# An attention stage on one Trainium2 core: another bank pair for the transposed scores, and elementwise work moved from VectorE to GpSimd and ScalarE

## The chip, the core and the metric

The kernel is one program on one core of a Trainium2 chip. The metric is device microseconds (us) from one launch to its end, lower being better. A core has TensorE (PE, with its weight loads as PEld), VectorE (DVE), ScalarE (ACT), GpSimd (POOL) and the queue engine SyncE (SP). Each of them takes its own instructions in order; they meet at semaphores only. PSUM has eight banks here, each 128 partitions by 512 float32.

## The reference, cut to what matters

Two layers, each a gated cross attention and a gated mixture of experts, on `x` of 4 x 256 tokens by 256. The change lies in the second attention, which stands between the first layer's experts and the second layer's:

```python
x = x + tanh(g_ffn[0]) * L0_ffn(layernorm(x))                 # 32 experts, 4 per token
# second cross attention, on x of (4, 256, 256) and ctx of (4, 256, 64)
q = layernorm(x).reshape(B, S, 8, 4, 8).transpose(0, 2, 3, 1, 4)   # 8 kv heads of 4 query heads of width 8
k = v = ctx.reshape(B, S, 8, 8).transpose(0, 2, 1, 3)
scores = einsum('bkgsd,bktd->bkgst', q, k) / sqrt(8)
out = einsum('bkgst,bktd->bkgsd', softmax(scores), v)
x = x + tanh(g_xattn[1]) * out.transpose(0, 3, 1, 2, 4).reshape(B, S, 256)
x = x + tanh(g_ffn[1]) * L1_ffn(layernorm(x))                 # shared part and 32 experts, 6 per token
```

## The kernel before

The 1024 tokens stand as eight tiles of 128 (`NT`), two to each of the four batches (`NB`). The first layer's experts leave each token's four results in memory (`ys_d`). For a tile `n`, `gather(n)` fetches them by four indirect DMAs that GpSimd issues, into `yk[:, n % 2]`, and `combine(n)` adds them, weighted, into `x[:, n]` (four dependent VectorE instructions). A gather of tile `n` waits until tile `n - 2` is combined, since they share a buffer. Layer norm of a pair of tiles is `ln_stats` (VectorE), `ln_rstd` (a power on GpSimd) and `ln_apply` (VectorE). `q_split(n)` then splits the tile into a rounded part, a rest and a copy, in `q_tok`, which lies over `k_tok` and bears that name in the profile. TensorE transposes it (`q_flip(u)`, two for each tile), and ScalarE stores it to `qS` (`q_save`).

The attention runs over 64 steps (`NSTEP`), 16 to a batch, 4 to a quarter; a quarter is two kv heads. For each step:

- `s_mm` (L1038) makes two blocks ("units") of scores with queries as rows, and `unit_max` (L1507) takes their row maxima. These run two quarters ahead of the rest. There are 128 units, on banks 0 to 2 in turn. After eight units `max_flip` transposes the maxima, `save_max` (L1515) writes them negated to `neg_mT`, and SyncE copies them by DMA into row 24 of `qS`, so that the next matmul subtracts them.
- `st_mm` (L1064) makes the transposed scores of the step in banks 4 and 5, ScalarE takes their exponentials into `ex` (L670), three buffers, and `av_mm` (L1084) multiplies those with the values `v1`. The bank of the products alternates between 6 and 7 from quarter to quarter.
- At the end of a quarter `save_oq` stores the products, `o_flip` transposes them, and `add_o` divides by the sums and adds to `x` (L1522, L1524, L1528). Bank 3 is shared by the transposes `q_flip`, `max_flip` and `o_flip`; each waits in `bank3_free` until the earlier users have been read.

The order is written out by hand in a loop over the steps on each engine. Tables say at which step a pair of tiles is combined and normed (`STATS_AT`: pair 1 at step 0, pair 2 at step 6, pair 3 at step 22), scaled (`APPLY_AT`: steps 1, 8, 24), split (`SPLIT_AT`: steps 1, 3, 13, 17, 29, 33) and transposed (`QFLIP_AT`: steps 2, 3, 5, 7, 15, 17, 19, 21, 31, 33, 35, 37). Pair 0 is done ahead of the loop. GpSimd's loop issues the gathers of tiles 4 and 5 at steps 2 and 3, of 6 and 7 at 18 and 19; since GpSimd waits there only for data, it runs ahead of the steps. From step 52 on the layer norm and the router of the next layer are woven in.

## Time and profile before

| | us |
|---|---|
| median of three runs | 716.64 (712.05 to 720.57) |
| the profiled execution, its own time | 715.75 |
| its span, first to last instruction | 713.9 |
| PE busy in the span | 577.5 (81%) |
| DVE busy | 423.8 (59%) |
| ACT busy | 217.0 (30%) |
| POOL busy | 138.3 (19%) |

A row of the profile gives an instruction's line in the kernel, its engine and its operands, "out<-in". In a group of instructions the count comes first, then busy time and the mean in ns, and then the idle time of the engine just before them with what ended it. In the timeline a row has its start, its length, and in brackets the idle time ahead of it. An idle time that ended by "remote" was ended by something that the profile doesn't name. "PEclk" is the clock granted to TensorE, 1.00 for 2.4 GHz and 0.50 for 1.2 GHz. TensorE's instructions overlap, so that lengths of neighbours can't be summed; starts can be compared. The stage in question goes from about 304 us to 496 us.

### The profile page before, as it was taken

Reading aid. Unit: us, or ns where it says so; the run is one execution under the profiler, and the core shown is the slowest. Engines: PE = TensorE matmul, PEld = TensorE weight load, DVE = VectorE, ACT = ScalarE, POOL = GpSimd, SP = SyncE. Lnnn points to the kernel's source line nnn. Section 1 sums busy time; section 2 is a strip of 40 time slices with the busy share of each in tenths; the row PEclk is TensorE's granted clock in tenths of the full one; section 3 lists DMA queues with packets and bytes.
Section 4 is the critical chain, followed back from the end, with each engine's and each line's share of the span. In section 5 each row is a group of like instructions: output and inputs, shape, how many; then the busy total and the mean of one; then the engine's idle time right before and its main releaser. Section 6 shows DMA issues by size and latency. Waiting matters only on the chain.

```text
span 713.9 us, 11375 instructions
## 1 busy us (share of the span) xinstructions
PE 577.5 (81%) x3663; PEld 450.3 (63%) x3663; DVE 423.8 (59%) x1037; ACT 217.0 (30%) x427; POOL 138.3 (19%) x132
## 2 busy tenths in 40 slices
PE   5765103999999999907778979886899999999997
PEld 3454002888888888705344435443678998899996
DVE  4852500333233332337775899977658888888887
ACT  2644001333333333301243647655411111111110
POOL 1210673000000000064421000011312222233220
PEclk9855555999999999955555889997879999999999
DMA  9999223233233233132201000000034444444432
GB/s 329 429 398 367 74 104 103 77 97 94 89 97 96 90 93 97 57 96 59 56 28 38 2 2 3 2 3 15 19 96 143 141 146 139 134 132 132 132 132 88
DMA packets 43875, 79.07 MB, mean 111 GB/s; under 512 B 5659, under 2 KB 32443, under 8 KB 43068
## 3 DMA queue, kind: packets, MB, share of 16 engines
q1 hardware_dynamic: 30876, 60.92, 25.1%
q10 hardware_dynamic: 9888, 9.24, 3.8%
q0 software_dynamic: 3072, 8.39, 3.7%
q8 instruction: 24, 0.39, 0.2%
q14 instruction: 15, 0.12, 0.1%
HBM read 56.51 MB, written 21.89 MB: 110 GB/s over the span
## 4 chain that ended last, share of the span: by engine, by line
PE 67%; DVE 14%; issue 9%; ACT 4%; DMA 2%; another core or an unknown queue 1%; POOL 1%; SPq 0%; DVEq 0%; ACTq 0%
PE psum L919 13%; PE psum L947 13%; PE psum L707 9%; PE psum L868 8%; PE psum L861 6%; PE psum L887 4%; PE psum L889 4%; PE psum L1064 3%; PE psum L1084 3%; ACT ex L670 3%; DVE row_max L1507 2%; DVE x L1389 2%; PE psum L1038 2%; DMA router<-in_router 1%
## 5 line engine op out<-in xcount | busy, mean ns | idle before, releaser
L1507 DVE TENSOR_REDUCE row_max<-psum 128x2 f32<-128x512 f32 x128 | 81.4, 683 | 17.6 <-PE psum L1038 17.0
L670 ACT ACTIVATE ex<-psum 128x1024 f32<-128x1024 f32 x64 | 65.6, 1024 | 63.1 <-PE psum L1064 53.2
L367 POOL TENSOR_TENSOR w_lo<-w_raw,w_hi 128x512 fp32r<-128x512 f32 x34 | 53.2, 1566 | 151.9 <-ACT w_hi L512 151.9
L1368 DVE TENSOR_TENSOR act<-gated,psum 128x96 f32<-128x96 f32 x63 | 16.0, 254 | 92.0 <-ACT gated L611 92.0
L402 POOL DMA_INDIRECT yk<-ys_scratch,slot_of x32 | 31.5, 984 | 198.7 <-DMA ys_scratch<-yb 189.6
L512 ACT ACTIVATE w_hi<-w_raw 128x512 fp32r<-128x512 f32 x34 | 21.5, 632 | 157.2 <-PE psum L947 157.2
L1378 DVE COPY actT<-psum 128x256 f32<-128x256 f32 x63 | 26.8, 425 | 70.4 <-PE psum L707 70.4
L868 PE MATMUL psum<-w_c,xTb 128*128 x252 | 65.7, 384 | 0.0
L707 PE MATMUL psum<-ident,xg 128*128 128x128 f32 x126 | 24.6, 280 | 43.8 <-DMA xg<-xs_scratch 43.8
L707 PE MATMUL psum<-ident,k_tok 128*128 128x128 f32 x128 | 29.0, 390 | 34.8 <-DVE k_tok L1501 20.7
L1459 DVE SCALAR_TENSOR_TENSOR product<-psum,cwB 128x512 f32<-128x512 f32 x64 | 44.3, 692 | 20.6 <-PE psum L919 18.4
L1038 PE MATMUL psum<-kS,qS 32*128 32x256 f32 x256 | 43.5, 362 | 13.3 <-DVE row_max L1507 12.9
L861 PE MATMUL psum<-w_e,xTb 128*128 x252 | 53.7, 336 | 0.3 <-issue 0.3
L707 PEld LDWEIGHTS psum<-ident,k_tok 128*128 128x128 f32 x128 | 21.5, 200 | 45.8 <-DVE k_tok L1501 22.0
L1084 PE MATMUL psum<-ex,v 128*32 128x256 f32 x512 | 49.3, 463 | 0.5 <-ACT ex L670 0.5
L707 PEld LDWEIGHTS psum<-ident,xg 128*128 128x128 f32 x126 | 17.7, 142 | 50.8 <-issue 44.4
L947 PEld LDWEIGHTS psum<-w_hi,act_hi 128*128 128x128 f32 x272 | 42.8, 195 | 8.8 <-issue 2.5
L611 ACT ACTIVATE gated<-psum 128x224 f32<-128x224 f32 x63 | 22.5, 358 | 84.0 <-PE psum L868 84.0
L919 PE MATMUL psum<-xT_hi,w_hi 128*128 128x512 f32 x136 | 47.1, 428 | 0.9 <-POOL w_lo L367 0.9
L1064 PE MATMUL psum<-qS,kS 32*128 32x256 f32 x256 | 37.6, 376 | 10.8 <-ACT ex L670 10.4
L868 PEld LDWEIGHTS psum<-w_c,xTb 128*128 128x128 f32 x252 | 43.6, 193 | 3.4
L1466 DVE TENSOR_TENSOR act_lo<-product,act_hi 128x512 fp32r<-128x512 f32 x64 | 44.3, 692 | 2.2
(197 smaller groups left out, 1142.0 us busy)
## 6 DMA issues: line engine op xcount, KB each, us to landing
cwB<-cw_scratch SPq DMA_DIRECT2D x31, 512.0 KB, 4.0
w_e<-in_we SPq DMA_DIRECT2D x4, 2560.0 KB, 22.6
w_raw<-in_w SPq DMA_DIRECT2D x34, 256.0 KB, 3.9
xs_scratch<-yb ACTq DMA_DIRECT2D x1, 8064.0 KB, 69.4
xg<-xs_scratch SPq DMA_DIRECT2D x63, 128.0 KB, 2.3
ys_scratch<-yb SPq DMA_DIRECT2D x63, 128.0 KB, 1.7
w_c<-in_wc SPq DMA_DIRECT2D x2, 3072.0 KB, 25.9
out_x<-x SPq DMA_DIRECT2D x4, 256.0 KB, 2.4
```

What stands on the lines that cost most here:

```text
L367: pool.tensor_tensor(w_lo[:, slot, :], w_raw[:, slot, :], w_hi[:, slot, :].bitcast(F32), ALU.subtract).then_inc(wlo_done, 1)
L670: sc.activation(ex[:, step % 3], psum[:, 4:6, :].rearrange("p g (j s) -> p (g j) s", j=2), ACT.Exp, scale=SCORE_SCALE).then_inc(exp_done, 1)
L707: ins = pe.transpose(out, src, ident[0:n, 0:n])
L861: pe.matmul(to, xTb[:, b % 2, k], w_e[:, bass.ds(e0 + 2 * INTER0 * k, 2 * INTER0)], start=(k == 0), stop=(k == KC - 1), skip_group_check=True)
L868: last = pe.matmul(to, xTb[:, b % 2, k], w_c[:, bass.ds(c0 + 2 * P * k, 2 * P)], start=(k == 0), stop=(k == KC - 1), skip_group_check=True)
L919: last = pe.matmul(bank[h], wp[:, slot, D + k * P:D + (k + 1) * P], xp[:, k, h * HALF:(h + 1) * HALF], start=(m == 0), stop=(m == 5))
L947: last = pe.matmul(bank[4 + n // 2][:, (n % 2) * D:(n % 2 + 1) * D], ap[:, h, tt * P:(tt + 1) * P], wp[:, slot, 0:D], start=first and n % ...
L1038: last = pe.matmul(bank[gs % 3][:, jj * S:(jj + 1) * S], qS[32 * g:32 * g + 32, j, (2 * b + st) * P:(2 * b + st + 1) * P], kS[32 * g:32 * ...
L1064: last = pe.matmul(bank[4 + gi][:, jj * S:(jj + 1) * S], kS[32 * g:32 * g + 32, j, b * S + tc * P:b * S + (tc + 1) * P], qS[32 * g:32 * g ...
L1084: last = pe.matmul(bank[6 + qi % 2][at:at + QW, gp * S:(gp + 1) * S], v1[:, 2 * b + tc, 2 * q + jj], ex[:, step % 3, 2 * gi + jj, :], star ...
L1459: ve.scalar_tensor_tensor(gated, bank[h], 0.0, w, ALU.max, ALU.mult).then_inc(gated_done, 1)
L1507: ve.tensor_reduce(row_max[:, 2 * b + st, 2 * jp:2 * jp + 2, g], bank[gs % 3].rearrange("p (j t) -> p j t", j=2), AX.X, ALU.max).then_inc( ...
```

## The change

Seven things, all in the second attention:

1. The transposed scores alternate between banks 2, 3 and banks 4, 5 from step to step. `st_mm` stands a step earlier in TensorE's order, and waits for the exponentials of two steps before.
2. To make room, the score units have two banks (0 and 1) instead of three, the products have bank 6 alone, and the transposes share bank 7.
3. `combine`, for pairs 1 to 3, goes to GpSimd: four multiplications and four additions for each tile, where VectorE had four fused instructions. Pair 0 stays.
4. `ln_apply` of those pairs and `q_split` of all eight tiles go to GpSimd.
5. The sum of the output into `x` goes to GpSimd; the factor tanh(g) is multiplied into `v1` once instead.
6. `save_max` goes from VectorE to ScalarE.
7. The second unit of scores of a step is issued behind `av_mm` instead of ahead of it. `logits_flip` uses banks 1 and 2 for its two halves.

```diff
+            def combine(n):
+                pool.wait_ge(yk_in[n % 2], 16 * TOP0 * (n // 2 + 1))
+                for k in range(TOP0):
+                    y = yk[:, n % 2, k]
+                    pool.tensor_tensor(y, y, weight_of[:, n, k:k + 1].broadcast_to([P, D]), ALU.mult).then_inc(pool_chain, 1)
+                adds[0] += TOP0
+                for k in range(TOP0):
+                    pool.wait_ge(pool_chain, 1 + adds[0])
+                    ins = pool.tensor_tensor(x[:, n], yk[:, n % 2, k], x[:, n], ALU.add)
+                    if k == TOP0 - 1:
+                        ins.then_inc(x_done[1], 1)
+                    else:
+                        ins.then_inc(pool_chain, 1)
+                        adds[0] += 1
+            def ln_apply(b):
+                for n in (2 * b, 2 * b + 1):
+                    pool.wait_ge(rstd_ready, 7 + b)
+                    pool.tensor_scalar(xn[:, n], x[:, n], mv[:, n, 0:1], rstd[:, n:n + 1],
+                                       ALU.subtract, ALU.mult).then_inc(xn_ready, 1)
+            def add_o(qi):
+                pool.wait_ge(ot_read, qi + 1)
+                pool.tensor_tensor(xs, o_tok[:].rearrange("p s i d -> p s (i d)"), xs, ALU.add).then_inc(o_added, 1)
...
             ln_rstd(6, (0, 1))
+            q_split(0)
+            q_split(1)
             gather(2)
             gather(3)
-            ln_rstd(7, (2, 3))
             for step in range(NSTEP):
+                if step in STATS_AT:
+                    nb = STATS_AT[step]
+                    combine(2 * nb)
+                    combine(2 * nb + 1)
+                    ln_rstd(6 + nb, (2 * nb, 2 * nb + 1))
+                if step in APPLY_AT:
+                    ln_apply(APPLY_AT[step])
+                if step in SPLIT_AT:
+                    q_split(SPLIT_AT[step])
                 if step in (2, 3):
                     gather(step + 2)
                 if step in (18, 19):
                     gather(step - 12)
+                if step % 4 == 2 and step > 4:
+                    add_o(step // 4 - 1)
...
+            def save_max(mq):
+                sc.wait_ge(mT_ready, mq + 1)
+                sc.activation(neg_mT[:, mq % 2], bank[7][0:QH, 0:S], ACT.Copy, scale=-1.0).then_inc(mT_saved, 1)
...
-                sc.activation(ex[:, step % 3], psum[:, 4:6, :].rearrange("p g (j s) -> p (g j) s", j=2), ACT.Exp,
+                sc.activation(ex[:, step % 3], psum[:, 2 + 2 * (step % 2):4 + 2 * (step % 2), :].rearrange("p g (j s) -> p (g j) s", j=2), ACT.Exp,
...
-                if step:
-                    pe.wait_ge(exp_done, step)
+                if step >= 2:
+                    pe.wait_ge(exp_done, step - 1)
...
-                if step % 4 == 0 and qi >= 2:
-                    pe.wait_ge(oq_saved, qi - 1)
+                if step % 4 == 0 and qi:
+                    pe.wait_ge(oq_saved, qi)
...
                 if st in STATS_AT:
-                    combine(2 * STATS_AT[st])
-                    combine(2 * STATS_AT[st] + 1)
                     ve.wait_ge(x_done[1], 2 * STATS_AT[st] + 2)
                     ln_stats(pair_of(STATS_AT[st]))
```

Three places show the order of instructions. The first is GpSimd from the gathers of tiles 0 and 1 up to the power of step 6, before. `yk<-ys_scratch` with x8 is two gathers, `v` is `v1`:

```order
L402 DMA yk<-ys_scratch,slot_of 128x256 x8
L409 MEMSET v 128x64x23
L410 MEMSET v 128x64
L411 TENSOR_TENSOR v<-ctx_hi,ctx_lo 128x64x8
L362 TENSOR_TENSOR rstd<-var,half_pow 128x2
L402 DMA yk<-ys_scratch,slot_of 128x256 x8
L362 TENSOR_TENSOR rstd<-var,half_pow 128x2
L402 DMA yk<-ys_scratch,slot_of 128x256 x8
L362 TENSOR_TENSOR rstd<-var,half_pow 128x2
```

On the same engine now, the piece from the gathers of tiles 2 and 3 (steps 0 to 3, where L421 and L425 are the multiplications and additions of `combine`, L436 is `ln_apply`, L446 to L449 `q_split`):

```order
L403 DMA yk<-ys_scratch,slot_of 128x256 x8
L421 TENSOR_TENSOR yk<-yk,weight_of 128x256 x4
L425 TENSOR_TENSOR x<-yk,x 128x256 x4
L421 TENSOR_TENSOR yk<-yk,weight_of 128x256 x4
L425 TENSOR_TENSOR x<-yk,x 128x256 x4
L363 TENSOR_TENSOR rstd<-var,half_pow 128x2
L436 TENSOR_SCALAR xn<-x,mv,rstd 128x256 x2
L446 CAST k_tok<-xn 128x32x8
L448 TENSOR_TENSOR k_tok<-xn,k_tok 128x32x8
L449 COPY k_tok<-k_tok 128x32x8
L403 DMA yk<-ys_scratch,slot_of 128x256 x4
L446 CAST k_tok<-xn 128x32x8
```

Behind every pair's gathers there now stand sixteen instructions of `combine`, and the gathers of the next pair have the scaling and the splits ahead of them.

GpSimd's steps 18 to 22 now, where L456 is the sum of a quarter into `x`:

```order
L403 DMA yk<-ys_scratch,slot_of 128x256 x4
L456 TENSOR_TENSOR x<-o_tok,x 128x2x64
L403 DMA yk<-ys_scratch,slot_of 128x256 x4
L421 TENSOR_TENSOR yk<-yk,weight_of 128x256 x4
L425 TENSOR_TENSOR x<-yk,x 128x256 x4
L421 TENSOR_TENSOR yk<-yk,weight_of 128x256 x4
L425 TENSOR_TENSOR x<-yk,x 128x256 x4
L363 TENSOR_TENSOR rstd<-var,half_pow 128x2
```

Between the gathers of tiles 6 and 7 there is now an instruction that waits for VectorE's step 18.

TensorE over two steps of a quarter without `q_flip`, from the flip of the maxima to that of the output, before (the flips are `ident,row_max` for the maxima and `ident,oq` for the output):

```order
L707 MATMUL psum<-ident,row_max 8x128 x2
L1064 MATMUL psum<-qS,kS 128x256 x4
L1038 MATMUL psum<-kS,qS 128x256 x4
L1084 MATMUL psum<-ex,v 32x256 x4
L1064 MATMUL psum<-qS,kS 128x256 x4
L1038 MATMUL psum<-kS,qS 128x256 x4
L1084 MATMUL psum<-ex,v 32x256 x4
L707 MATMUL psum<-ident,oq 128x2x64 x4
```

and now:

```order
L776 MATMUL psum<-ident,row_max 8x128 x2
L1133 MATMUL psum<-qS,kS 128x256 x4
L1107 MATMUL psum<-kS,qS 128x256 x2
L1153 MATMUL psum<-ex,v 32x256 x4
L1107 MATMUL psum<-kS,qS 128x256 x2
L1133 MATMUL psum<-qS,kS 128x256 x4
L1107 MATMUL psum<-kS,qS 128x256 x2
L1153 MATMUL psum<-ex,v 32x256 x4
L1107 MATMUL psum<-kS,qS 128x256 x2
L776 MATMUL psum<-ident,oq 128x2x64 x4
```

The four matmuls of two units are parted by `av_mm`, and `st_mm` (L1133) now belongs to the step after. The instructions are the same in kind and number.

ScalarE in those quarters now (`neg_mT` is `save_max`); before, the row of `neg_mT` was absent and `oq` stood one exponential later:

```order
L737 ACTIVATE ex<-psum 128x1024 x4
L727 ACTIVATE neg_mT<-psum 8x256
L703 ACTIVATE oq<-psum 128x512
L737 ACTIVATE ex<-psum 128x1024 x4
L727 ACTIVATE neg_mT<-psum 8x256
```

## Rows read from the trace of the kernel before

**Rows 1.** The page's second part: TensorE's granted clock in 40 slices of 17.8 us

```profile
PEclk9855555999999999955555889997879999999999
```

**Rows 2.** Busy time in four stretches; behind the engines: PEclk, DMA share, GB/s

```profile
382.00:398.00 16.00, 15.91 (x112) 7.84 (x110) 10.73 (x22) 7.23 (x8) 0.00 (x0) 0.50 0.01 2
398.00:410.00 12.00, 10.74 (x121) 5.99 (x120) 10.26 (x23) 8.69 (x12) 0.00 (x0) 1.00 0.01 2
410.00:418.00 8.00, 3.74 (x29) 1.51 (x28) 7.10 (x18) 1.53 (x2) 0.72 (x1) 0.60 0.00 0
420.00:468.00 48.00, 43.21 (x496) 23.68 (x493) 44.08 (x93) 33.22 (x40) 0.34 (x1) 1.00 0.01 3
```

**Rows 3.** Groups by line of the attention, 318 to 501 us, VectorE

```profile
L1507 DVE TENSOR_REDUCE row_max<-psum 128x2 f32<-128x512 f32 x128 | 81.4, 683 | 17.6 <-PE psum L1038 17.0 <-remote 0.5
...
L1389 DVE SCALAR_TENSOR_TENSOR x<-yk,weight_of,x 128x256 f32<-128x256 f32 x27 | 12.8, 483 | 0.8
...
L1515 DVE TENSOR_SCALAR neg_mT<-psum 8x256 fp32r<-8x256 f32 x16 | 6.5, 406 | 4.8 <-PE psum L707 2.6 <-remote 2.2
```

**Rows 4.** Groups of GpSimd in the whole span, by shape

```profile
L367 POOL TENSOR_TENSOR w_lo<-w_raw,w_hi 128x512 fp32r<-128x512 f32 x34 | 53.2, 1566 | 151.9 <-ACT w_hi L512 151.9
L402 POOL DMA_INDIRECT yk<-ys_scratch,slot_of x32 | 31.5, 984 | 198.7 <-DMA ys_scratch<-yb 189.6 <-issue 9.1
...
L435 POOL TENSOR_TENSOR act_lo<-nonlin,act_hi 128x512 fp32r<-128x512 f32 x4 | 5.1, 1273 | 8.4 <-ACT act_hi L661 8.4
...
L385 POOL TENSOR_TENSOR neg_mr<-neg_mr,rstd 128x2 f32<-128x2 f32 x3 | 0.8, 279 | 0.2
L354 POOL MEMSET yb<- 128x256 f32 x1 | 0.3, 312 | 0.3 <-POOLq L1644 0.3
```

**Rows 5.** Timeline around 320 us: last gather issue, its combination, first split

```profile
313.78 0.95 POOL L402 DMA_INDIRECT yk<-ys_scratch,slot_of  x1 [0.31 <-issue]
316.53 2.70 DVE L1389 SCALAR_TENSOR_TENSOR x<-yk,weight_of,x 128x256 f32<-128x256 f32 x4 [2.90 <-DMA yk<-ys_scratch,slot_of]
...
322.00 0.29 DVE L1498 CAST k_tok<-xn 128x256 fp32r<-128x256 f32 x1
322.32 0.43 DVE L1500 TENSOR_TENSOR k_tok<-xn,k_tok 128x256 f32<-128x256 f32 x1
```

**Rows 6.** Timeline: combinations at steps 0, 6 and 22, a power, next maxima

```profile
339.70 3.98 DVE L1389 SCALAR_TENSOR_TENSOR x<-yk,weight_of,x 128x256 f32<-128x256 f32 x8
...
345.04 0.72 POOL L362 TENSOR_TENSOR rstd<-var,half_pow 128x2 f32<-128x2 f32 x1 [13.46 <-DVE var L1171]
...
362.82 4.00 DVE L1389 SCALAR_TENSOR_TENSOR x<-yk,weight_of,x 128x256 f32<-128x256 f32 x8
...
408.32 4.00 DVE L1389 SCALAR_TENSOR_TENSOR x<-yk,weight_of,x 128x256 f32<-128x256 f32 x8
...
413.50 2.48 DVE L1507 TENSOR_REDUCE row_max<-psum 128x2 f32<-128x512 f32 x4
```

**Rows 7.** Timeline of ScalarE: exponentials of steps 11, 31, 39 and 43

```profile
380.49 1.02 ACT L670 ACTIVATE ex<-psum 128x1024 f32<-128x1024 f32 x1 [5.42 <-remote]
...
427.61 1.02 ACT L670 ACTIVATE ex<-psum 128x1024 f32<-128x1024 f32 x1 [0.77 <-PE psum L1064]
...
442.52 1.02 ACT L670 ACTIVATE ex<-psum 128x1024 f32<-128x1024 f32 x1 [0.59 <-PE psum L1064]
...
449.25 1.02 ACT L670 ACTIVATE ex<-psum 128x1024 f32<-128x1024 f32 x1 [0.76 <-PE psum L1064]
```

**Rows 8.** Timeline of TensorE at full clock: pieces of a step and of a quarter

```profile
448.71 0.50 PE L1064 MATMUL psum<-qS,kS 32*128 32x256 f32 x4
449.05 0.40 PE L1038 MATMUL psum<-kS,qS 32*128 32x256 f32 x4
449.38 0.64 PE L1084 MATMUL psum<-ex,v 128*32 128x256 f32 x8
...
451.67 0.38 PE L707 MATMUL psum<-ident,row_max 128*8 128x128 f32 x2
```

More of the change, by code:

```diff
@@ L412, in _ @@
                                ALU.add).then_inc(v_set, 1)
+            adds = [0]
+            def combine(n):
[12 more added lines that the diff above has]
+                        adds[0] += 1
@@ L673, in _ @@
                     q_save(QFLIP_AT[step])
-                if step % 4 == 1 and step > 4:
+                if step % 4 == 0 and step // 4 + 1 < 4 * NB:
+                    save_max(step // 4 + 1)
+                if step % 4 == 0 and step:
                     save_oq(step // 4 - 1)
@@ L812, in logits_flip @@
                 for n in range(4 * h, 4 * h + 4):
-                    flip(bank[2][:, n * E:(n + 1) * E], cwT[:, n * P:(n + 1) * P],
+                    flip(bank[LFBANK[h]][:, n * E:(n + 1) * E], cwT[:, n * P:(n + 1) * P],
                          logits_ready if n % 4 == 3 else None)
@@ L1046, in max_flip @@
                 pe.wait_ge(max_done, 8 * (mq + 1))
-                bank3_free()
+                tray_free()
                 for st in range(2):
-                    flip(bank[3][0:QH, st * P:(st + 1) * P],
+                    flip(bank[7][0:QH, st * P:(st + 1) * P],
                          row_max[:, 2 * b + st, 2 * q:2 * q + 2].rearrange("p j g -> p (j g)"),
@@ L1063, in st_mm @@
                         g, j = 2 * gp + gi, 2 * q + jj
-                        last = pe.matmul(bank[4 + gi][:, jj * S:(jj + 1) * S],
+                        last = pe.matmul(bank[2 + 2 * (step % 2) + gi][:, jj * S:(jj + 1) * S],
                                          kS[32 * g:32 * g + 32, j, b * S + tc * P:b * S + (tc + 1) * P],
@@ L1105, in _ @@
             max_flip(0)
-            for gs in range(8, 15):
+            for gs in range(8, 14):
                 s_mm(gs)
             st_mm(0)
-            for gs in range(15, 16):
-                s_mm(gs)
+            s_mm(14)
+            st_mm(1)
+            s_mm(15)
             for step in range(NSTEP):
                 b, k = step // STEPS, step % STEPS
-                if step:
-                    st_mm(step)
+                if step and step + 1 < NSTEP:
+                    st_mm(step + 1)
                 ahead = 8 * (step // 4 + 2) + 2 * (step % 4)
@@ L1544, in _ @@
                     unit_max(ahead + 1)
-                if st % 4 == 0 and st // 4 + 1 < 4 * NB:
-                    save_max(st // 4 + 1)
                 if st % 4 == 2 and st > 4:
```

86 lines of the change are left out of this document (40 added, 46 removed).

## The prediction

> **What bounds the kernel now.** I read the strip of the granted clock first, then a table of stretches, then VectorE's groups by line, then the timelines. The strip [rows 1] has a run of fives from 300 us on: the whole first part of the attention runs with TensorE at 1.2 GHz. The table [rows 2] gives the rest. From 382 to 398 TensorE is never idle (15.91 of 16 us) and its clock is 0.50, so it is the bound; 112 matmuls go through in 16 us, 7.0 for each us. From 420 to 468 it is at full clock, with 496 matmuls in 48 us, 10.3 for each us, and busy for 43.21 us; VectorE is busy for 44.08. Neither has much room there. Between them come stops: VectorE combines a pair of tiles for 4.0 us and norms it for 1.2 more at steps 0, 6 and 22, TensorE soon lacks banks for scores, and all wait (at step 22 the maxima go on at 413.50, 5.18 us after the combination began [rows 6]). After the last one TensorE is at 0.60 of its clock on average for 8 us [rows 2]. Once, at step 11, ScalarE waits 5.42 us for something that the trace doesn't name [rows 7], while GpSimd issues the gathers of tiles 6 and 7.
>
> A quarter without q flips takes 449.25 - 442.52 = 6.73 us; the two before it took (442.52 - 427.61) / 2 = 7.46 each [rows 7], 1.86 us a step. At the low clock a step costs 1.75 x 10.3 / 7.0 = 2.6 us.
>
> **What the change takes from VectorE.** Six tiles' combinations at 4 x 0.48 us are 11.6 us, sixteen `save_max` at 0.41 are 6.5 [rows 3], eight splits at two copies of 0.29 and a subtraction of 0.43 are 8 [rows 5]. With the scalings and the sums into `x` that is about 34 us of busy time. Little of it lies where only VectorE is late, so it is no gain as such. What counts is when GpSimd delivers.
>
> **GpSimd's prices.** The trace has no two-input float32 instruction of 128 x 256 there. The nearest are 128 x 512 at 1.273 us (alone) and 1.566 (beside a busy VectorE), and 128 x 2 at 0.279 with one input on the way [rows 4]. Between 0.28 and 1.27 by width, 256 columns give 0.77; half of 1.27 is 0.64. I take 0.73. Bounds: 0.64, and 0.90 if the ratio 1.566 / 1.273 holds here too. Below them, and unlikely, is the price of a one-input fill of 128 x 256, 0.31 [rows 4]. For one-input copies and the scaling I take 0.5, between 0.31 and 0.73. So a split costs 0.5 + 0.73 + 0.5 = 1.8 with its waits, against 1.0. A pair's combination is 16 x 0.73 and some 0.3 of waits, 12.0 us, against 4.0; bounds 10.2 and 14.4.
>
> The Trainium skill (GPSIMD Engine Reference, Elementwise side by side) counts about 2.6 cycles for each element of a two-input instruction on GpSimd against about 1 on VectorE. By its figure and 1.2 GHz, 256 columns would be an estimated 0.55 us and dispatch, and sixteen of them some 10 to 11 us.
>
> **The start.** The splits of tiles 0 and 1 stand on GpSimd between the power and the gathers of tiles 2 and 3. The first split begins at 322.0 as before [rows 5]. TensorE gets each tile about 0.8 to 1.8 us later: 1.0 us late at the first scores. The scaling of `v1` lies ahead, in time in which GpSimd waits for the power's input: nothing. The gathers begin at 322.0 + 3.6 + 0.2 = 325.8. A gather instruction costs 0.98 + 9.1/31 = 1.28 us [rows 4], eight 10.2: they are issued at 336.0. A gather has landed 316.53 - 313.78 - 0.95 = 1.8 us after its last issue [rows 5], which is hidden behind the first tile's combination. Sixteen instructions end at 348.0, and with the statistics (1.2 us) VectorE goes on at 349.2. Before it did so at 339.70 + 5.2 = 344.9 [rows 6]. **Step 0: 4.3 us late**, the first 1.0 contained in it.
>
> **Step 6.** From 349.2 GpSimd has, in order: power 0.7, two scalings 1.0, split 1.8 (352.7), gather of tile 4 5.1 (357.8), split 1.8 (359.6), gather of tile 5 5.1 (364.7), combination 12.0 (376.7). Plus statistics, VectorE goes on at 377.9; before at 362.82 + 5.2 = 368.0 [rows 6]. VectorE and TensorE get there early enough: before they took 17.9 us from the one point to the other, so they arrive by about 367 and wait. **Step 6: 9.9 us late.** No work covers this wait, since the score banks are full after one step.
>
> **Steps 6 to 22.** Before, 408.32 - 368.0 = 40.3 us with the stop of 5.4 in them. Now the gathers of tiles 6 and 7 are no longer there (they stand behind the sums of steps 14 and 18), so I take that stop as gone; otherwise 5 us more. TensorE works without a gap from 378.3, and before such a stretch lasted 16 us (382 to 398) until the clock rose [rows 2]. In 16 us at 2.6 pass six steps, up to 12; ten more at 1.8 to 1.86 give 412.5 against 408.3: 4 us late at this point.
>
> **Step 22.** Step 18 of VectorE is four steps before, 405.1; GpSimd's sum ends at 405.6, gather of tile 7 at 410.7, combination at 422.7, and VectorE goes on at 423.9 instead of 413.50. **Step 22: 10.4 us late.** This hangs on the order alone: the gather of tile 7 waits for a sum of step 18, four steps or 7.4 us are ahead, and 17 us of GpSimd's work are in them. TensorE is idle for 11 us instead of 4, and starts at the low clock again. Before it got back after some 4 us, in the earlier place after 16. At 2.6 for 1.8 a third of that time is lost: between 0 and 4 us more than before; I take 1, nearer to the same place.
>
> **Steps 22 to 63.** Here the two bank pairs should help: TensorE no longer waits for the exponential of the step before. What is late next? From the starts in [rows 8]: transposed scores 0.34, two units 0.33, products 0.57, flip of the maxima 0.37, flip of the output 0.6; a quarter is 4 x 1.24 + 1.0 = 5.9 us of TensorE. ScalarE's new order adds two waits: `save_max` stands behind the exponential of step 4m and waits for TensorE's flip, issued 1.65 us into that step. Then come 0.4 and `oq` 0.5, and TensorE's products of step 4m, 2.2 us in, wait for `oq` until 2.55, since they have one bank. The exponential of step 4m + 1 is queued behind both and ends at 3.55, and TensorE wants it at 3.3. That is 0.35 + 0.3, so 6.6 us a quarter, against 6.73. With q flips both ways give about 7.5. TensorE's busy share, 43.21 of 48, caps the gain at a tenth, 5 to 7 us over these steps. I take -2, between -6 and +2.
>
> **The end.** GpSimd's last sum now stands ahead of `w_low(0, 0)`, a 1.27 us instruction [rows 4], that the next layer's first matmuls wait for: +0.5.
>
> **The sum.** 10.4 + 1 - 2 + 0.5 = +9.9. Against the profiled execution, 715.75 us, that is 725.7; the median of the runs lies 0.9 above that execution, so **726**.
>
> **Rivals.**
> - *Same.* GpSimd at 0.64, with copies at 0.31: combinations 1.8 us shorter and splits about 0.9 in all sooner at the start. Steps 0, 6 and 22 come 2.7, 5 to 6 and 7.5 us earlier, so 2.9 late at step 22; with the caps of the later steps used in part, 716 to 723. The low bound is half of a measured row, which speaks for it. 0.27.
> - *Dear.* 0.9 for each of GpSimd's instructions, because VectorE's maxima run beside them: 2.4 us more in each combination, 7 in sum, and the low clock stays longer, 3: 733 to 740. VectorE is stopped for most of each combination, and that speaks against it. 0.15. The Trainium skill (GPSIMD Engine Reference, Specifications) says GpSimd shares its interfaces to the memory with VectorE, with contention where VectorE's instruction has two such inputs; here VectorE mostly reads PSUM.
> - *Faster.* GpSimd does float32 at 128 x 256 at the price of the fill, 0.31 to 0.4, so that a pair takes 6 us. It decides from where a combination fits into the four steps ahead, about 0.4 for each instruction. Then steps 0, 6 and 22 lose nothing, the 5.4 us stop is gone, TensorE is dense sooner, and the later steps give up to 6: 700 to 708. Against it are both 128 x 512 rows. 0.1.
> - *It doesn't do what it says.* The stop at step 11 returns with the gathers elsewhere (+3 to +5), within the forecast's range.
>
> Forecast, 720 to 733, has 0.48. A measurement of this kernel, whose runs differ by 1.2%, tells about 1% from no change, 709.5 to 723.8. From the cases: faster 0.11, same 0.28, slower 0.61. The range for 8 in 10, 713 to 738, takes in the cheap and the dear price.
>
> **What the new profile would show.** Right: VectorE idle for about 7 to 10 us ahead of its statistics at steps 0, 6 and 22, ended by GpSimd's last addition; `x<-yk` on GpSimd at about 0.7; quarters of 6.5 to 6.8 us at full clock from 430 on, with ScalarE waiting for a flip ahead of `neg_mT` once a quarter; fives in the clock up to about 395 and again after 424. Wrong: additions below 0.45 us; quarters below 6.2; the clock at full before step 6; or gathers that land late and stop the maxima by themselves.

## The result, and the profile after

| | before | after |
|---|---|---|
| median of ten runs each on the same chip | 716.81 us (712.05 to 729.29) | 769.09 us (767.27 to 775.71) |
| ratio, with its 95% interval | | 1.0765 (1.0715 to 1.0816) |
| profiled execution, its own time | 715.75 | 772.45 |
| its span | 713.9 | 770.6 |

The forecast was 726 us, with a range of 713 to 738. The sign was right; the loss is 52 us instead of 9. (Some executions of any kernel here come out some per cent slower; they are left out of every ratio but stand in the medians and ranges, so where the two differ the ratio counts.)

The page of the kernel after, busy time and then the granted clock in 40 slices of 19.3 us. The first line answers to the table of before, the second to [rows 1]:

```profile
PE 642.9 (83%) x3663; PEld 485.1 (63%) x3663; DVE 398.4 (52%) x951; ACT 218.2 (28%) x443; POOL 197.2 (26%) x227
...
PEclk9955556999999999555555555556889999999999
```

VectorE has 25 us less to do and GpSimd 59 more, about as meant. But TensorE is busy for 65 us more with the same instructions, and the strip says why: from the stage's begin on it has eleven fives in a row and a six, where [rows 1] has five fives. Stretches of the stage (columns as in [rows 2]: PE, PEld, DVE, ACT, POOL, then the clock):

```profile
386.00:423.00 37.00, 37.00 (x218) 19.98 (x216) 17.30 (x29) 15.38 (x21) 11.50 (x17) 0.50 0.08 24
436.00:486.00 50.00, 49.46 (x282) 26.93 (x282) 23.48 (x40) 19.78 (x27) 7.67 (x13) 0.50 0.01 2
486.00:520.00 34.00, 34.00 (x220) 17.74 (x217) 17.91 (x31) 14.12 (x18) 1.37 (x3) 0.50 0.00 1
530.00:545.00 15.00, 13.78 (x119) 6.77 (x117) 9.95 (x32) 9.33 (x14) 1.72 (x3) 0.82 0.01 2
```

In the first and the third TensorE isn't idle for one moment, for 37 and 34 us, and stays at 1.2 GHz. The clock rises at about 535 us, when the score units are over; it had been low since about 338 us. Matmuls go through at 6.5 a us (220 in 34), where [rows 2] has 10.3.

GpSimd's sum of each quarter into `x` marks the quarters:

```profile
486.29 0.45 POOL L456 TENSOR_TENSOR x<-o_tok,x 128x128 f32<-128x128 f32 x1 [13.89 <-DVE o_tok L1577]
497.53 0.46 POOL L456 TENSOR_TENSOR x<-o_tok,x 128x128 f32<-128x128 f32 x1 [10.79 <-DVE o_tok L1577]
508.77 0.46 POOL L456 TENSOR_TENSOR x<-o_tok,x 128x128 f32<-128x128 f32 x1 [10.78 <-DVE o_tok L1577]
520.01 0.46 POOL L456 TENSOR_TENSOR x<-o_tok,x 128x128 f32<-128x128 f32 x1 [10.79 <-DVE o_tok L1577]
```

A quarter takes 11.24 us; in [rows 7] it is 6.73. The powers of steps 0, 6 and 22 on GpSimd stand right behind the stops. After:

```profile
310.57 0.99 POOL L403 DMA_INDIRECT yk<-ys_scratch,slot_of  x1 [188.99 <-DMA ys_scratch<-yb]
...
353.38 0.73 POOL L363 TENSOR_TENSOR rstd<-var,half_pow 128x2 f32<-128x2 f32 x1 [1.35 <-DVE var L1242]
...
382.08 0.73 POOL L363 TENSOR_TENSOR rstd<-var,half_pow 128x2 f32<-128x2 f32 x1 [1.35 <-DVE var L1242]
...
435.88 0.73 POOL L363 TENSOR_TENSOR rstd<-var,half_pow 128x2 f32<-128x2 f32 x1 [1.35 <-DVE var L1242]
```

The rows of before that answer to these, beside the first power in [rows 6]:

```profile
304.97 0.98 POOL L402 DMA_INDIRECT yk<-ys_scratch,slot_of  x1 [189.59 <-DMA ys_scratch<-yb]
...
368.18 0.72 POOL L362 TENSOR_TENSOR rstd<-var,half_pow 128x2 f32<-128x2 f32 x1 [12.09 <-DVE var L1171]
413.68 0.72 POOL L362 TENSOR_TENSOR rstd<-var,half_pow 128x2 f32<-128x2 f32 x1 [34.53 <-DVE var L1171]
```

The stage itself began 5.60 us later in the execution after (310.57 - 304.97). Nothing of the change lies ahead of it, and over all profiles of this study that first gather begins between 304.97 and 313.51, so this is put to the executions. Then the difference of the two spans, 56.7 us, parts as follows: 5.6 so; at step 0, 353.38 - 345.04 - 5.60 = 2.7 late; at step 6, 8.3; at step 22, 16.6; and behind step 22, (770.6 - 435.88) - (713.9 - 413.68) = 34.5. The sum 5.6 + 16.6 + 34.5 is 56.7. **Most of the loss lies where GpSimd has next to nothing to do.**

GpSimd's groups of the stage, by shape, as in [rows 4]:

```profile
L425 POOL TENSOR_TENSOR x<-yk,x 128x256 f32<-128x256 f32 x24 | 17.4, 726 | 1.9
L421 POOL TENSOR_TENSOR yk<-yk,weight_of 128x256 f32<-128x256 f32 x24 | 14.0, 617 | 0.1
L436 POOL TENSOR_SCALAR xn<-x,mv,rstd 128x256 f32<-128x256 f32 x6 | 7.3, 1219 | 0.1
...
L446 POOL CAST k_tok<-xn 128x256 fp32r<-128x256 f32 x8 | 3.3, 413 | 0.5 <-DVE xn L1248 0.5
L449 POOL COPY k_tok<-k_tok 128x256 f32<-128x256 f32 x8 | 3.2, 397 | 0.0
```

An addition costs 0.726 us, which is the 0.73 that was taken; a scaling 1.22 instead of 0.5. The waits of the stage that VectorE's statistics have for GpSimd, total, count and longest:

```profile
DVE bn L1234 <- POOL x L425: 11.7, 3, 6.5
```

### The profile page after: what moved, and what is told of

Its sections match the earlier page's. It is cut to its first block, busy times and chain, and to the rows that moved or that the text cites. A ratio compares the mean times of both kernels' runs of the same rounds, so it can differ in the third digit from the quotient of the medians.

```text
span 770.6 us, 11418 instructions
## 1 busy us (share of the span) xinstructions
PE 642.9 (83%) x3663; PEld 485.1 (63%) x3663; DVE 398.4 (52%) x951; ACT 218.2 (28%) x443; POOL 197.2 (26%) x227
## 4 chain that ended last, share of the span: by engine, by line
PE 71%; POOL 9%; issue 8%; DVE 8%; DMA 2%; ACT 2%; SPq 0%; DVEq 0%; POOLq 0%
PE psum L988 12%; PE psum L1016 12%; PE psum L776 9%; PE psum L937 7%; PE psum L1153 6%; PE psum L930 6%; PE psum L1107 5%; PE psum L956 4%; PE psum L958 3%; POOL yk L403 3%; PE psum L1133 3%; POOL x L425 2%; POOL yk L421 2%; DMA router<-in_router 1%; PE psum L861 1%
## 5 line engine op out<-in xcount | busy, mean ns | idle before, releaser
L1566 DVE TENSOR_REDUCE row_max<-psum 128x2 f32<-128x512 f32 x128 | 86.2, 690 | 89.6 <-PE psum L1107 86.5
L1107 PEld LDWEIGHTS psum<-kS,qS 32*128 32x128 f32 x256 | 58.4, 307 | 60.7 <-issue 58.6
L1107 PE MATMUL psum<-kS,qS 32*128 32x256 f32 x256 | 85.7, 470 | 12.2 <-DVE row_max L1566 11.7
L737 ACT ACTIVATE ex<-psum 128x1024 f32<-128x1024 f32 x64 | 63.1, 1013 | 28.4 <-PE psum L1133 28.4
L1153 PE MATMUL psum<-ex,v 128*32 128x256 f32 x512 | 65.5, 604 | 0.4 <-ACT oq L703 0.4
L1133 PE MATMUL psum<-qS,kS 32*128 32x256 f32 x256 | 53.1, 471 | 0.2 <-ACT ex L737 0.2
```

The source lines that it names most:

```text
L737: sc.activation(ex[:, step % 3], psum[:, 2 + 2 * (step % 2):4 + 2 * (step % 2), :].rearrange("p g (j s) -> p (g j) s", j=2), ACT.Exp, scal ...
L1107: last = pe.matmul(bank[gs % 2][:, jj * S:(jj + 1) * S], qS[32 * g:32 * g + 32, j, (2 * b + st) * P:(2 * b + st + 1) * P], kS[32 * g:32 * ...
L1133: last = pe.matmul(bank[2 + 2 * (step % 2) + gi][:, jj * S:(jj + 1) * S], kS[32 * g:32 * g + 32, j, b * S + tc * P:b * S + (tc + 1) * P], ...
L1153: last = pe.matmul(bank[6][at:at + QW, gp * S:(gp + 1) * S], v1[:, 2 * b + tc, 2 * q + jj], ex[:, step % 3, 2 * gi + jj, :], start=(gp == ...
L1566: ve.tensor_reduce(row_max[:, 2 * b + st, 2 * jp:2 * jp + 2, g], bank[gs % 2].rearrange("p (j t) -> p j t", j=2), AX.X, ALU.max).then_inc( ...
```

## The experiments

Ratios are to the kernel before on the same chip.

### Which of the seven things costs it

**Units together again** in the changed kernel (of change 7 the order is undone):

```diff
                 if ahead < 32 * NB:
                     s_mm(ahead)
+                    s_mm(ahead + 1)
                 if step >= 1:
                     av_mm(step - 1)
-                if ahead < 32 * NB:
-                    s_mm(ahead + 1)
```

> The changed kernel, with the two score units of a step issued one behind the other again, ahead of the products, as before the change. Theory O (order): with the units parted TensorE gets through 6.5 matmul records a us at 1.2 GHz instead of 7.0, and so the clock never rose; then it rises here within some 20 us of the stop at step 6, quarters fall from 11.2 to about 6.7 us, and the time is 720 to 735. Theory S (supply): it is GpSimd's late deliveries and the stops that they make which hold the clock down; then 765 to 770. Theory B (banks): two score banks and the transposed scores a step ahead set the pace; 760 to 770.

Measured: 739.4 us, ratio 1.0337 (1.0298 to 1.0376); 24.6 us over before on that chip instead of 52. Its stretches show both clocks:

```profile
425.00:450.00 25.00, 20.79 (x140) 10.83 (x140) 13.79 (x27) 8.39 (x11) 9.21 (x15) 0.50 0.01 2
460.00:500.00 40.00, 36.33 (x389) 20.36 (x388) 32.19 (x66) 26.94 (x38) 3.81 (x7) 1.00 0.01 3
```

At the low clock a quarter takes 9.98 us (432.89 to 442.87 between exponentials), at the full one 7.07 (473.44 to 480.51). So units apart cost 11.24 - 9.98 = 1.26 us a quarter at the same low clock, and the rest of the gain is the clock: it came back at about 410 us, fell in the stop of step 22, and came back again at about 457. The time lies 4 us above the range that theory O gave.

**GpSimd's work back on VectorE**, in the changed kernel (changes 3 to 5 undone):

> The changed kernel, with the combination, the scaling, the split and the sum into x back on VectorE as before; banks, order of TensorE and negated maxima on ScalarE as changed. Theory S: the clock rises as before, 710 to 722. Theory O and B: the stops of step 0, 6 and 22 shrink by some 10 us together, but the clock stays at 1.2 GHz through the attention: 755 to 765.

Measured: 772.23 us, 1.0776 (1.0733 to 1.082). Nothing is won back.

```profile
400.00:500.00 100.00, 95.54 (x552) 51.39 (x552) 54.79 (x108) 40.32 (x55) 0.72 (x1) 0.50 0.01 2
```

TensorE is busy for 95.54 of 100 us at the low clock without any stop by GpSimd. The theory that late supply holds the clock down falls. But the 10 us that shorter stops were to give back even at the low clock did not come either, so the prices of the parts don't simply add.

**The GpSimd part alone**, in the kernel before (changes 3 to 5 done):

> The kernel before, with the combination, the scaling, the split and the sum into x on GpSimd as in the change, all else as before. This is the part that my prediction costed at about +10: 722 to 730 by theories O and B. Theory S: the clock stays low here too, 760 to 770.

Measured: 729.2 us, 1.0187 (1.0138 to 1.0235), some 13 us more than before, where the forecast had 10.4 at step 22. VectorE's statistics wait for GpSimd three times here, 20.2 us in all, the longest 8.8. A quarter at full clock takes 6.74 (exponentials at 460.47 and 467.21), as before: relieving VectorE gives nothing.

**The order of the units alone**, one edit to the kernel before:

```diff
-                    s_mm(ahead + 1)
                 if step >= 1:
                     ...
+                if ahead < 32 * NB:
+                    s_mm(ahead + 1)
```

> The kernel before, with one edit: the second score unit of a step stands behind the products instead of ahead of them. Putting the units together in the changed kernel gave back 30 us. Theory O: the order does it alone, the clock stays at 1.2 GHz here from the start of the attention to its end, 745 to 760. Rival B2 (the order hurts only where there are two score banks and a transposed block a step ahead): 714 to 722.

Measured: 765.53 us, 1.0527 (1.0453 to 1.0602), 37 us for moving two matmuls behind the four of `av_mm`. The kernel before took 728.52 us on this chip, 12 more than in the first comparison.

```profile
382.00:398.00 16.00, 12.78 (x78) 6.75 (x79) 9.19 (x20) 5.29 (x6) 1.89 (x2) 0.50 0.09 26
440.00:520.00 80.00, 80.00 (x480) 42.01 (x478) 45.62 (x90) 32.51 (x37) 0.00 (x0) 0.50 0.01 2
```

Against [rows 2]: in 80 us without a gap 480 matmuls, 6.0 a us, at 1.2 GHz throughout; before, 16 us of such work stood ahead of the full clock. Done alone in the kernel before, and undone alone in the changed one (e1_pairs_together), this edit decides whether the clock comes back: the cause of the loss, shown by itself.

**Banks and maxima alone** (changes 1, 2 and 6 in the kernel before, units together):

> Of the change only the bank pairs, the single product bank and the negated maxima on ScalarE: GpSimd's work is back on VectorE and the units stand together. If the three parts add, this is 769 - 30 - 14 = 725; if the two bank pairs help at all once the clock is free, below 715; if two score banks hold the clock down by themselves, 740 and more.

Measured: 734.86 us against 728.52 of before on that chip. Only two of its four runs count, 726.99 and 731.48, so no interval comes with it, and they don't show a loss. A quarter at full clock takes 7.47 us, longer than the 6.73 of before. ScalarE over one such quarter, and TensorE and VectorE in it:

```profile
470.79 0.37 ACT L669 ACTIVATE neg_mT<-psum 8x256 fp32r<-8x256 f32 x1 [2.25 <-PE psum L718]
471.07 0.57 ACT L645 ACTIVATE oq<-psum 128x512 f32<-128x512 f32 x1
...
475.44 2.63 DVE L1519 TENSOR_REDUCE row_max<-psum 128x2 f32<-128x512 f32 x4
...
476.27 1.06 PE L1049 MATMUL psum<-kS,qS 32*128 32x256 f32 x4 [0.15 <-DVE row_max L1519]
...
478.25 0.37 ACT L669 ACTIVATE neg_mT<-psum 8x256 fp32r<-8x256 f32 x1 [2.25 <-PE psum L718]
```

ScalarE idles for 2.25 us ahead of `neg_mT`, as foretold; but four maxima stand in a row at 475.44, and the two units at 476.27, which take 0.40 elsewhere, take 1.06 since one of two banks has to be read first. To part the two waits, the same kernel with `save_max` on VectorE:

> The kernel with the bank pairs alone, and the negated maxima back on VectorE, so that only the banks and the transposed scores a step ahead differ from before. In the run with the maxima on ScalarE a quarter took 7.47 us at full clock, with ScalarE idle for 2.25 us ahead of the negated maxima and TensorE waiting 0.36 for the stored products. If that wait is what the quarter lost against 6.73, quarters are 6.7 to 6.9 here and the time is 5 us under that run. If it is the two score banks, quarters stay at 7.4 or get longer, since VectorE has 0.4 us more in each.

Measured: 729.2 us against 716.34, 1.0243 (1.0155 to 1.0331). The quarters stay at 7.49 (455.99 to 463.48, 470.95, 478.42). ScalarE's wait is not the reason. From 463.4 to 478.4 us, two quarters, TensorE waits for row maxima, in `s_mm`, and never for the stored products, which speaks for the missing third score bank. No run gave that bank back by itself, so it is not shown. The second pair of banks brings nothing that shows.

**The parts in the traces.** Split as above, by the first gather, the power of step 22 and the end of the span. The order alone, then GpSimd's part alone:

```profile
309.00 0.98 POOL L402 DMA_INDIRECT yk<-ys_scratch,slot_of  x1 [190.23 <-DMA ys_scratch<-yb]
...
431.52 0.72 POOL L362 TENSOR_TENSOR rstd<-var,half_pow 128x2 f32<-128x2 f32 x1 [47.10 <-DVE var L1172]
```

```profile
310.33 0.99 POOL L402 DMA_INDIRECT yk<-ys_scratch,slot_of  x1 [189.82 <-DMA ys_scratch<-yb]
...
423.74 0.73 POOL L362 TENSOR_TENSOR rstd<-var,half_pow 128x2 f32<-128x2 f32 x1 [1.35 <-DVE var L1229]
```

| against the trace of before, us | late at step 22 | more behind it |
|---|---|---|
| the changed kernel | 16.6 | 34.5 |
| order alone (e5, span 764.0) | 13.8 | 32.3 |
| GpSimd's work undone (e2) | 18.7 | 37.8 |
| units together (e1) | 11.7 | 5.1 |
| GpSimd's part alone (e3, span 724.5) | 4.7 | 0.5 |
| banks, maxima on VectorE (e11) | 3.3 | 2.9 |

Each line is one execution, and they come from several chips. The order alone makes 46 of the 51 us. GpSimd's part alone was 2.7 us late at step 0 and 8.2 at step 6 (powers at 353.09 and 381.78), as in the changed kernel, but only 4.7 at step 22, since the clock came back at about 387 us:

```profile
380.00:400.00 20.00, 16.66 (x172) 8.60 (x172) 16.40 (x33) 10.30 (x12) 9.25 (x15) 0.83 0.01 2
```

Its ratio says 13 us, its trace some 5 without the shift of the first gather; where the rest lies is open.

### What lifts the clock and what holds it

**Transposes or one dense matmul in each step**, in the changed kernel, into the bank that the next unit overwrites:

> The changed kernel with two more transposes of 128 x 128 in each step with score units (112 in all), into the bank that the next unit then overwrites; they compute nothing that is used. If the low clock is what costs the 52 us, and TensorE's activity is what sets it, more work makes the kernel faster: at full clock the 112 transposes cost 112 x 0.145 = 16 us, and the time is 725 to 745. If the clock isn't the cause, they add 112 x 0.26 = 29 us at the low clock: about 795.

> The changed kernel with one matmul of 128 x 128 by 512 columns more in each of 56 steps, its result overwritten by the next unit. The 112 transposes didn't raise the clock and cost 27 us. Theory A (the clock follows how densely the array streams columns; a transpose of 128 columns in 0.26 us is too thin, this one isn't): the clock rises within the attention, the matmuls cost 12 us at full clock, and the time is 735 to 755. If the clock is set by something else: 769 + 56 x 0.43 = 793.

Measured: 796.13 us (1.1139, 1.1065 to 1.1214) and 801.31 us (1.1028, 1.0935 to 1.1122). The stretch from 440 to 500 us has the clock at 0.50 in both. The additions cost the low clock's price and lift nothing.

**The same in the first 18 steps of the kernel before:**

> The kernel before with the same dense matmul in each of its first 18 steps, where its clock was low until 398 us. Theory A: the clock rises some 10 to 30 us sooner; the matmuls cost 18 x 0.43 = 8 us at most, each 10 us at full clock give 3 back: 708 to 716. Otherwise 720 to 723.

Measured: 742.57 us, 1.0194 (1.0114 to 1.0273). The clock rose later, at about 427 us instead of 398, 14 us behind the last of the added matmuls (413.3). It fell again in the stop of step 22 and came back at about 462. But the added matmul stands between the two units of its step, so this edit parts them as e5_order_alone did with `av_mm`, and it can't tell the one effect from the other. What falls is the theory that one dense matmul makes up for it.

**Three dense matmuls of 512 columns in each step:**

```diff
+                    if True:
+                        pe.wait_ge(max_done, ahead)
+                        for _ in range(3):
+                            pe.matmul(bank[(ahead + 1) % 2], kS[:, 0, 0:P], kS[:, 1, 0:4 * P], start=True, stop=True)
```

> The changed kernel with three more matmuls of 512 columns in each of 56 steps, ahead of the second unit's place, into the bank of the unit that is written next (their product isn't used). One such matmul in each step left the clock at 1.20 GHz. Theory D (a larger share of dense work inside the steps lifts the clock): the stretch from about 335 to 533 us goes to 1.00; at 0.21 us each the 168 matmuls cost some 36 us and the clock gives back some 30 to 40: 765 to 780 us. Theory B (only dense work in one piece lifts it): the clock stays at 0.50, the matmuls cost 0.43 to 0.5 us each, 72 to 84 us more than 769: 840 to 855 us.

Measured: 788.5 us, 1.1032 (1.0992 to 1.1071), between both.

```profile
440.00:490.00 50.00, 50.00 (x224) 26.84 (x221) 15.13 (x25) 14.09 (x19) 5.16 (x10) 0.50 0.01 1
500.00:540.00 40.00, 38.90 (x314) 21.31 (x312) 21.55 (x38) 17.59 (x22) 1.83 (x4) 1.00 0.01 2
```

The clock does rise, just short of 400 and, after it had fallen in a stop, at about 493 us, long before the units are over; but for 50 us it stays low with this mixture too. More dense work inside the steps helps a little and costs more than it brings: a quarter at full clock takes 10.6 us with twelve of them in it.

**Two bursts of thirty dense matmuls**, ahead of the scores of steps 8 and 24 of the changed kernel:

```diff
+                if step in (8, 24):
+                    tray_free()
+                    for _ in range(30):
+                        pe.matmul(bank[7], kS[:, 0, 0:P], kS[:, 1, 0:4 * P], start=True, stop=True)
```

> The changed kernel with two bursts of 30 dense matmuls (128 x 128 by 512 columns, results unused), ahead of the scores of steps 8 and 24, where TensorE stands still for some 5 us in any case. 30 of them take 13 us at 1.2 GHz. Theory H (the parted order runs at full clock once something has lifted it): quarters of 7 us afterwards and 730 to 750. Theory L (the parted order can't hold the clock up): the clock is high for a few us behind each burst and falls again; 769 + 2 x 8 or so, 780 to 787.

Measured: 745.4 us, 1.0305 (1.0223 to 1.0386): by the ratios some 33 us faster than the changed kernel, for work that it doesn't need. The ratio rests on two of the five runs, 733.11 and 737.23 us. The profiled one is the slowest, 768.41, and not among them, so its rows show what can happen, not what those two did:

```profile
392.00:400.00 8.00, 7.39 (x78) 3.99 (x79) 6.32 (x11) 5.39 (x8) 1.87 (x4) 1.00 0.02 4
440.00:448.00 8.00, 7.45 (x76) 4.22 (x76) 6.24 (x12) 5.40 (x9) 1.86 (x4) 1.00 0.01 3
460.00:500.00 40.00, 40.00 (x239) 21.31 (x238) 18.68 (x31) 17.39 (x23) 1.37 (x3) 0.50 0.01 2
```

While each burst runs the clock rises to full, and right behind it the quarter with units apart takes 7.19 us (sums into `x` at 395.95 and 403.14), 0.11 more than with units together in the next run. Then it falls at about 450 us, and TensorE did not stop ahead of that: these are all its waits from 436 to 456 us, total, count and longest:

```profile
PE psum L1153 <- ACT oq L703: 0.7, 2, 0.4
```

So this order did not win the full clock by itself in any trace here, and did not keep it in this one. Two of the runs were as fast as the kernel with units together and no bursts (735.7 to 740.84 us); their clock in this stage is not on record.

**The same bursts with the units together:**

> The changed kernel with the two units of a step together, and the two bursts of thirty matmuls ahead of the scores of steps 8 and 24. With units apart the same bursts gave 745 us, and units together without bursts 739. If the order costs by the clock alone, the bursts bring both to the same time: 735 to 745 us. If the order has a price of its own at full clock, this kernel is faster than 739 by what the bursts save in its own low stretches (some 8 quarters at 2.9 us, less 13 for the bursts): 725 to 735 us.

Measured: 727.28 us, 1.0207 (1.0171 to 1.0243).

```profile
360.00:380.00 20.00, 20.00 (x110) 12.66 (x109) 6.08 (x14) 6.95 (x10) 16.84 (x25) 0.61 0.14 41
380.00:400.00 20.00, 18.62 (x198) 10.33 (x196) 14.57 (x26) 11.41 (x16) 10.13 (x16) 1.00 0.06 16
...
420.00:440.00 20.00, 19.09 (x188) 11.17 (x186) 15.71 (x31) 11.28 (x16) 7.54 (x13) 1.00 0.01 2
...
454.00:457.00 3.00, 2.86 (x25) 1.05 (x25) 2.07 (x4) 2.81 (x3) 0.00 (x0) 0.53 0.03 8
457.00:460.00 3.00, 2.87 (x30) 1.88 (x28) 2.29 (x6) 1.03 (x2) 0.46 (x1) 0.90 0.00 0
```

The full clock comes back within the first burst, and from 420 us on it holds until past 450; a quarter takes 7.08 us. At 454 us it falls here too, behind no wait but one of 0.4 us, and is back three us later; with units apart it fell at 450 and was still at 0.50 at 500. By the ratios, 1.0207 against 1.0305, 7 us lie between the two kernels with bursts. At full clock the order costs only 0.11 us a quarter, at the low clock 1.26; how the 7 us part between these and a clock that fell isn't shown. What remains, 2.1% or some 15 us over before, is the rest of the change and the bursts' own time, which no run parts.

### Row groups

The matmuls of a unit and of `st_mm` use 32 rows of the array each: of the four query heads of a kv head, each has its own 32 rows, a row group. In the timeline after, at the low clock, a unit that stands alone between `av_mm` and a flip takes 0.72 us (489.43 to 490.15), and TensorE is busy all that time. Two runs change the order of the units, each in its own way, and ask whether it matters which row groups meet. The first:

```diff
-                b, jp, st, g = gs // 32, gs // 8 % 4, gs // 4 % 2, gs % 4
+                b, jp, st, g = gs // 32, gs // 8 % 4, gs // 2 % 2, (gs % 8 // 4 * 2 + gs % 2 + 2) % 4
```

> The kernel before, with the eight units of a quarter in another order, so that the units of a step always lie in the two row groups of the array that the step's transposed scores don't use (before: in two of four steps). In the trace of before such a step took 0.74 us for its eight score matmuls at 1.2 GHz, the others 1.15; at full clock 0.46 to 0.63 against 0.67. Theory R (what the parted order loses is the overlap of row groups, and with more of it the clock rises sooner): 5 us from the low stretch at 0.2 us a step, and the clock rises some us sooner: 700 to 711. If the overlap has nothing to do with the clock and the wait for the exponential covers the rest: 712 to 718.

Measured, in the kernel before: 711.03 us against 716.34, 0.9972 (0.9936 to 1.0008), not clear of no change.

> The changed kernel with the units of a quarter ordered so that the first unit of each step lies in other row groups than the transposed scores it follows. Theory R: some more overlap, the low-clock quarter falls from 11.2 to about 10.5 us and the clock may rise within the attention: 735 to 762. If row groups don't matter: 767 to 771.

Measured, in the changed kernel: 761.99 us, 1.0688 (1.063 to 1.0747). A quarter at the low clock falls from 11.24 to 10.37 us, but the clock is still 0.50 from 440 to 500 us. So the groups explain part of the work's length, and this order of them did not bring the clock back.

### Can the low clock of the kernel before be got back?

**Bursts of twelve** at steps 1, 7 and 23, in the stops of the kernel before, with the order of e10:

> The kernel before, its units ordered by row groups, with a burst of twelve matmuls of 512 columns into bank 3 at steps 1, 7 and 23, in its stops. If a burst of some 3 to 5 us in one piece lifts the clock and the kernel's own order, with units together, keeps it afterwards, the low stretches of before behind steps 0 and 6 shrink: quarters of 6.7 to 7.5 us from 350 us on, 700 to 710 us, ratio 0.98 to 0.99. If twelve are too few or the clock falls again in the next stop, the bursts only cost their 2.5 to 5 us each where they aren't hidden in a stop: 712 to 722 us.

Measured: 716.8 us against 715.51, 1.0013 (0.9979 to 1.0046). In the profiled execution, 721.05 us and not one that the ratio counts, the clock rose behind the first two bursts (0.73 and 0.79 from 340 to 380 us), then fell behind the stop at step 11 (0.53 from 380 to 400).

**The gathers of tiles 6 and 7 apart**, to remove that stop:

```diff
                 if step in (18, 19):
+                    pool.wait_ge(ot_read, step - 16)
                     gather(step - 12)
```

> The kernel before with its units ordered by row groups (711.0 us by itself) and one edit more: the gather of tile 6 waits until the output of quarter 2 is taken (step 10), that of tile 7 until the output of quarter 3 is (step 14), so that eight issues in a row from 378 us on become four and four. If the stop of 5.4 us at step 11, which ended as the eighth issue did, comes from eight gathers in a row, it goes, TensorE isn't idle there and the clock comes back sooner: 703 to 708 us. If it comes from something else it stays: 710 to 714.

Measured: 718.63 us against 718.02, 0.9996 (0.9955 to 1.0037). The stop of 5.42 us in [rows 7] is replaced by one of 2.12, behind the gather of tile 7:

```profile
361.97 1.02 ACT L671 ACTIVATE ex<-psum 128x1024 f32<-128x1024 f32 x1 [4.09 <-remote]
...
396.57 1.02 ACT L671 ACTIVATE ex<-psum 128x1024 f32<-128x1024 f32 x1 [2.12 <-remote]
```

So the stop moves with the gathers and gets shorter when they are parted, but the time doesn't follow.

> The same with the bursts of twelve matmuls at steps 1, 7 and 23, which raised the clock to 0.79 at 360 to 380 us, until it fell again behind the stop at step 11. If that stop is gone, the clock holds from there and the low stretch of 380 to 400 us is gone: 698 to 706 us. If it falls again in the stop of step 22 alone, 705 to 712; if the bursts cost what they bring, the same as the kernel without them.

Measured: 717.13 us against 718.02, ratio 0.9886 (0.9779 to 0.9994), on three runs. Repeated:

> The same kernel as e17_gathers_and_bursts once more, since its interval, 0.978 to 0.999, rests on three runs. If the gain is real, the ratio is again below 1 with an interval that ends below it, at about 0.99; if it was the choice of runs, it is 0.995 to 1.005.

Measured: 712.82 us against 716.07, 0.9927 (0.9888 to 0.9965). Two stretches of the same kernel, from the profile of e17_gathers_and_bursts, 710.97 us:

```profile
340.00:380.00 40.00, 32.85 (x259) 19.25 (x256) 30.71 (x70) 16.17 (x19) 12.28 (x13) 0.79 0.12 35
380.00:400.00 20.00, 17.83 (x173) 9.32 (x173) 15.83 (x34) 12.11 (x17) 4.74 (x5) 0.83 0.15 42
```

A version faster than both kernels exists, by 0.7%: the kernel before with other row groups, gathers apart, and 36 matmuls whose product nobody uses. From 380 to 400 us it has 0.83 of the clock, where [rows 2] has 0.50 up to 398. Part of that is lost behind it: from 400 to 420 us it has 0.71 and from 420 to 440 us 0.86, where before has 0.83 and 1.00.

## Why the prediction was wrong

- **Steps 0 and 6 held.** Forecast 4.3 and 9.9 us late, measured 2.7 and 8.3, and 2.7 and 8.2 with GpSimd's part alone. A pair's combination, from the first multiplication to the end of the last addition, took 11.05 us at step 0 (forecast 12.0), since a multiplication with the broadcast weight takes 0.62 and not 0.73. The scaling was taken at 0.5 "between 0.31 and 0.73" and took 1.22, outside of both bounds; two of them are 1.4 us more in each pair, and lie ahead of the splits and gathers.
- **The step that failed is the one behind step 6**: "TensorE works without a gap from 378.3, and before such a stretch lasted 16 us (382 to 398) until the clock rose." It took the recovery as a property of an engine that works without a gap. TensorE did work without a gap, for 37 us there, and the clock didn't rise. With the order of before, in e3_gpsimd_alone, it rose about 5 us behind the stop of step 6, so the 16 us were no fixed time there either. The forecast listed the new place of the second unit in the text of the change and gave it no price; e5_order_alone shows that this edit alone costs 37 us, 5.3%. Step 22 was 16.6 us late instead of 10.4, and the part behind it took 34.5 more where the forecast had 0.5 less (+1, -2 and +0.5). Eight quarters at 11.24 instead of 6.73 alone would be 36; a few less, since some of them took 7.46 before.
- The Trainium skill (TensorE: Matmul & The Clock Gate, Part 1) says that the gate sets the clock by how busy the engine has been recently. By busy time as the profile counts it, this case's traces disagree: 100% busy in 80 us of e5_order_alone, at 1.2 GHz. What decides here is the order of the same matmuls.
- **The quarter at full clock.** Forecast 6.6 us, "since TensorE no longer waits for the exponential of the step before". Measured 7.08 with units together and 7.19 apart. The forecast priced ScalarE's waits, which came as foretold (2.25 us ahead of `neg_mT`, 0.37 for `oq`), but not two score banks instead of three, which sat in the same list of changes and to which the traces point, without a run that shows it. The term of -2 was about +3 for eight quarters (0.35 each), even without the clock.
- **The stop at step 11.** "I take that stop as gone" was right: no wait for something unnamed stands in ScalarE's rows after, from 330 to 450 us. It brought nothing, since the clock was low anyway. That the place of the gathers removes it isn't shown: with the same place, in e3_gpsimd_alone, VectorE still had such a stop of 3.40 us at 404.14.
- **The rivals.** All were about GpSimd's price. *Dear* came with 2.4 us in each combination and "the low clock stays longer, 3": the right mechanism, a tenth of the size and for another reason. That the clock might not come back at all had no place among them, though [rows 1] showed five slices of 17.8 us at that clock and [rows 2] that a step costs 2.6 us there against 1.8.

With both put right (units together, clock lifted), the rest of the change costs 2.07% (1.71 to 2.43) in e15_together_and_bursts, some 15 us with the bursts in it. That is near to the forecast's 10, and GpSimd's part alone, some 13 by its ratio, is near to the 10.4 of step 22. But its trace is only 4.7 us late there, so that this number came near for the reason given is not shown. The term that failed by far was TensorE's.

**What stays open.** Why adjacent units let the clock rise and parted ones don't. Rate alone doesn't decide: at the low clock e1_pairs_together and the row-group kernel of e12 put through about the same (9.98 and 10.37 us a quarter), and the first came back up. Three more dense matmuls in each step, evenly, lifted it after 50 us and more, thirty in one piece while they ran. No run separates the order from how densely the units, or their row groups, overlap. Nor was it tried to part the units in the kernel before by something other than `av_mm` or an added matmul, or to give the third score bank back by itself.

## What to carry to other kernels

Where a profile shows TensorE at its low clock for part of a stage, its order of matmuls is a price of its own: an edit that only moves two of them can decide whether the clock returns, and busy time doesn't tell. Give such an edit a rival, priced as the stage's whole remaining work at the low rate, here 4.5 us for each quarter. And relieving an engine pays only where a row shows others waiting for it; here VectorE's 25 us less bought nothing, and the move to GpSimd alone cost 1.9%.

## What the runs showed of the hardware

- TensorE stayed at 1.2 GHz for some 197 us (338 to 535) while busy for all but a few stops. With two transposes or one 512-column matmul more in each step it was still at 0.50 from 440 to 500 us; with thirty such matmuls in one piece it went to 1.00 while they ran, in both kernels that had them.
- It fell back from 1.00 with no wait over 0.4 us ahead of the fall: at 450 us with units apart, low past 500, and at 454 us with units together, back at about 457.
- GpSimd at 128 x 256 float32: copy 0.40, multiplication by a broadcast column 0.62, addition of two full tiles 0.73, but subtract-and-multiply by two columns 1.22 us, dearer than the addition although it reads one full tile only.
- Near the end of a row of gathers that GpSimd issues, ScalarE or VectorE often stand still for something that the profile doesn't name: 3.36 and 5.42 us in the kernel before, with eight issues in a row each time; 2.12 and 3.40 us with four in e16_gathers_parted and e3_gpsimd_alone; not at all in the changed kernel, with four and four as well.
